# Layer-1 entry of a Perceiver kernel reordered, head 0's splits spread out, and half of the denominator sums moved to GpSimd

## What was changed

Four things are changed. The order of the pieces' splits while head 0 runs: one piece behind each unit and one behind each step instead of two behind each step, the last piece behind the last chunk, its high part by ScalarE instead of VectorE; the split of head 1's key weights goes behind the keys of step 6 instead of ahead of its scores. At layer 1's entry the load of the second group's weights is issued ahead of the queries' copies. The own keys are masked ahead of the loop; their scores are taken at the end of step 1's chunk of keys, and their softmax is done in step 2 between the row maxima instead of at the end of step 1. GpSimd adds the two halves of a chunk together (`join_halves`), and TensorE then sums one tile for each pair of heads instead of two.

```diff
@@ -115,7 +115,7 @@
...
     PIECES, PIECE = 16, 1024
     UNITS = H // 2
-    DVE_HIGH = (3, 7, 11, 15)
+    DVE_HIGH = (3, 7, 11)
     act_high = [i for i in range(PIECES) if i not in DVE_HIGH]
@@ -437,12 +437,9 @@
...
                 if u == 0:
                     keys_high(0, 0)
-                    splits(0)
-
-            def splits(u):
-                for i in (2 * u + 2, 2 * u + 3):
-                    if i < PIECES:
-                        high(i)
+                    high(2)
+                elif u < UNITS - 1:
+                    high(2 * u + 1)
 
@@ -485,8 +482,8 @@
...
                 if ahead:
                     keys_high(*ahead)
-                if has_scores and not has_values:
-                    splits(ch + 1)
+                if has_scores and not has_values and ch < NCH - 1:
+                    high(2 * ch + 4 if ch < NCH - 2 else PIECES - 1)
                 if has_values and ch + 1 < NCH:
@@ -557,11 +554,6 @@
...
                 nc.vector.tensor_tensor(lo, part, hi.bitcast(F32), ALU.subtract).then_inc(low_done, 1)
 
-            def splits(u):
-                for i in (2 * u + 2, 2 * u + 3):
-                    if i < PIECES:
-                        split(i)
-
             def unit(u):
@@ -573,7 +565,9 @@
...
                     keys_low(0, 0)
                     squares_split(0, 0)
-                    splits(0)
+                    split(2)
+                elif u < UNITS - 1:
+                    split(2 * u + 1)
 
@@ -585,7 +579,7 @@
...
                         nc.vector.tensor_tensor(pt_lo[:, q, :], t_ps[:, q, :], pt_hi[:, q, :].bitcast(F32),
                                                 ALU.subtract).then_inc(ptlo_done, 1)
-                if ahead and ch == NCH - 2 and following(h, NCH - 1):
+                if ahead and ch == NCH - 2 and following(h, NCH - 1) and has_values:
                     split_wk(h + 1)
@@ -609,6 +603,8 @@
...
                     nc.vector.tensor_reduce(negmax[:], chunk_max[:], AX_X, ALU.max,
                                             negate=True).then_inc(max_done, 1)
+                if has_scores and not has_values and ch == NCH - 1:
+                    split(PIECES - 1)
                 if has_values and ch == NCH - 1:
@@ -627,8 +623,10 @@
...
                     keys_low(*ahead)
                     squares_split(*ahead)
-                if has_scores and not has_values:
-                    splits(ch + 1)
+                if has_scores and not has_values and ch < NCH - 2:
+                    split(2 * ch + 4)
+                if has_scores and not has_values and ch == NCH - 2:
+                    split_wk(h + 1)
                 if has_values and ch == NCH - 1:
@@ -1269,6 +1267,7 @@
...
     HALVES = [2 if m % NCH < NCH - 1 else 1 for m in range(N)]
     ADDED = [2 * sum(HALVES[:m]) for m in range(N + 1)]
+    JOINED = [2 * HALVES[:m].count(2) for m in range(N + 1)]
     with ExitStack() as ctx:
@@ -1328,8 +1327,8 @@
...
         shift_chain, shift_ready, change_ready, factor_done = map(
             t.sem, ("shift_chain", "shift_ready", "change_ready", "factor_done"))
-        s_done, exp_done, v_used, halves_done, sums_used = map(
-            t.sem, ("s_done", "exp_done", "v_used", "halves_done", "sums_used"))
+        s_done, exp_done, v_used, halves_done, halves_joined, sums_used = map(
+            t.sem, ("s_done", "exp_done", "v_used", "halves_done", "halves_joined", "sums_used"))
         total_scaled, total_done, norm_chain = map(t.sem, ("total_scaled", "total_done", "norm_chain"))
@@ -1376,12 +1375,14 @@
...
             sp.dma_start(affine[:], T["affine_k1"]).then_inc(const_loaded, 16)
             sp.dma_start(bv, T["bv1"].to_broadcast([P, HID])).then_inc(bv_loaded, 16)
+            sp.wait_ge(w_ready, 1)
+            load_weights(1)
             for place, part, made_by in ((0, q_high, high_made), (2, q_low, low_made)):
...
                     sp.dma_start(place_of_head(place, j), part[j * HD:(j + 1) * HD]).then_inc(q_landed, 16)
             for n in range(N):
-                if n % NCH == 0 and n // NCH + 1 < NG:
+                if n > 0 and n % NCH == 0 and n // NCH + 1 < NG:
                     sp.wait_ge(w_ready, n // NCH + 1)
@@ -1423,6 +1424,13 @@
...
                                             probs[:, first % SLOTS, :], probs[:, (first + 2) % SLOTS, :],
                                             ALU.add).then_inc(halves_done, 1)
+
+            def join_halves(m):
+                pool.wait_ge(halves_done, ADDED[m + 1])
+                for pair in range(2):
+                    joined = halves[:, (4 * m + pair) % SUMS, :]
+                    nc.gpsimd.tensor_tensor(joined, joined, halves[:, (4 * m + 2 + pair) % SUMS, :],
+                                            ALU.add).then_inc(halves_joined, 1)
 
@@ -1446,6 +1454,7 @@
...
                 if 0 <= m < N and HALVES[m] == 2:
                     add_halves(m, 1)
+                    join_halves(m)
 
@@ -1621,15 +1630,15 @@
...
                 u = m // SPAN
                 pe.wait_ge(halves_done, ADDED[m + 1])
+                at_least(pe, halves_joined, JOINED[m + 1])
 
...
                                             source[rows, j % 2 * S:(j % 2 + 1) * S], start=start, stop=stop)
 
-                for half in range(HALVES[m]):
-                    for j in range(HG):
-                        last = add(j, slice(0, P), halves[:, (4 * m + 2 * half + j // 2) % SUMS, :],
-                                   first_of_span(m) and half == 0, last_of_span(m) and half == 1)
+                for j in range(HG):
+                    last = add(j, slice(0, P), halves[:, (4 * m + j // 2) % SUMS, :],
+                               first_of_span(m), last_of_span(m) and HALVES[m] == 2)
                 for b in range(2 * HALVES[m], TPC):
@@ -1663,9 +1672,9 @@
...
                     if n == 1 and i == 2:
                         turn_own_keys()
-                    if n == 1 and i == 4:
+                    if n == 1 and i == 7:
                         own_scores()
-                    if n == 2 and i == 5:
+                    if n == 2 and i == 6:
                         turn_own_probs()
@@ -1825,8 +1834,8 @@
...
                 if n == 1:
                     own_keys()
+                if n == 2:
                     own_exps()
-                if n == 2:
                     copy_own_probs()
@@ -2051,6 +2060,7 @@
...
             heads_normed(2, ps[:, OUT, :], 2, own_k_normed)
             own_values_masked()
+            own_keys_masked()
             for n in range(STEPS + 3):
@@ -2065,23 +2075,20 @@
...
                     if k in (1, 2) and closed >= 0 and closed % NCH == 0:
                         (normalise, add_normed)[k - 1](closed // NCH)
+                    if n == 2 and k in (1, 3):
+                        own_softmax(k // 2)
                     if n == 3 and k in (4, 5):
...
                 if order.closes(p):
                     split_shifts(p // SPAN)
-                if n == 1:
-                    own_keys_masked()
-                    own_softmax(0)
                 if 0 < n < N:
...
                 if 0 < n < N:
                     keys_normed(n)
-                if n == 1:
-                    own_softmax(1)
                 if order.closes(p):
```

## What the kernel has to compute

```python
# layer 0: 16 heads of 128, x: 256 x 512, ctx: 4096 x 256
q = rmsnorm((ln(x) @ Wq).reshape(B, Sq, H, D), gq)
k = rmsnorm((ctx @ Wk).reshape(B, Skv, H, D), gk);  v = ctx @ Wv
x = x + softmax(q @ k.T / sqrt(D)) @ v @ Wo
...
# layer 1: 16 heads of 32; the last 16 rows of ctx ("own" keys below) have weights of their own
q = _ln((x @ Wq + bq).reshape(b, s1, H, HD), qn_w, qn_b)
k = _ln((y_main @ Wk + bk)...);  v = (y_main @ Wv + bv)...
k_dca, v_dca = ...(y_dca @ Wkv_dca + bkv_dca)...        # 16 rows
ctx = attn(q, k, v) + attn(q, k_dca, v_dca)
x = x + ctx @ Wo + bo
```

## Where the time went without the edit

| | us |
|---|---|
| profiled execution, its time | 1811.09 |
| its span | 1809.4 |
| PE (matmul) busy | 1681.6 (93%) |
| DVE busy | 1173.7 (65%) |
| ACT busy | 1158.7 (64%) |
| POOL busy | 442.5 (24%) |
| 1200 to 1600 us: POOL waiting for `cross_k_lo` of ACT (L1705) | 183.3 |

### Its profile

The page is one execution under the profiler, slowest core; times in us unless marked ns, Lnnn a source line. Parts: engine busy times, 40 slices in busy tenths (PEclk is TensorE's granted clock), DMA queues, the critical chain, the costliest instruction groups (busy, mean ns, idle before and its releaser), DMA issues. The chain is left out here.

```text
span 1809.4 us, 32655 instructions
## 1 busy us (share of the span) xinstructions
PE 1681.6 (93%) x10484; PEld 1307.5 (72%) x10484; DVE 1173.7 (65%) x2760; ACT 1158.7 (64%) x2331; POOL 442.5 (24%) x334
## 2 busy tenths in 40 slices
PE   7899999999999999999989999979999999986667
PEld 6588888888888888888875846457777777543344
DVE  5767777667777677777630521566777777518986
ACT  5788888788888788888850411136666666526834
POOL 1111211112122121221200000025545564510830
PEclk9999999999999999999999999989999999986558
DMA  5300000000000000000026033032222222540000
GB/s 202 101 1 7 6 3 6 6 3 6 6 3 6 6 3 6 6 3 3 4 97 243 1 125 143 16 89 69 70 67 73 71 68 64 196 153 30 1 1 12
DMA packets 54418, 89.41 MB, mean 49 GB/s; under 512 B 9633, under 2 KB 19369, under 8 KB 53682
## 3 DMA queue, kind: packets, MB, share of 16 engines
q1 hardware_dynamic: 53746, 87.65, 15.8%
q10 hardware_dynamic: 576, 0.52, 0.1%
HBM read 60.88 MB, written 0.52 MB: 34 GB/s over the span
## 5 line engine op out<-in xcount | busy, mean ns | idle before, releaser
L344 PE MATMUL cross_pc_ps<-layer_ctx_hl,cross_pt_hi 128*128 128x512 f32 x1024 | 369.8, 401 | 1.5 <-DVE cross_pt_lo L586 1.4
L669 POOL TENSOR_TENSOR cross_squares<-cross_squares 64x512 f32<-64x512 f32 x128 | 165.6, 1293 | 735.5 <-ACT cross_squares L451 735.5
L346 PE MATMUL cross_pc_ps<-layer_ctx_hl,cross_pt_lo 128*128 128x256 f32 x1024 | 286.7, 280 | 0.0
L603 DVE CUSTOM_DVE_ANT_0 cross_probs<-cross_s_ps,cross_rrms 128x512 f32<-128x512 f32 x256 | 166.7, 689 | 121.5 <-ACT cross_rrms L463 118.2
L586 DVE TENSOR_TENSOR cross_pt_lo<-cross_t_ps,cross_pt_hi 128x512 fp32r<-128x512 f32 x256 | 177.1, 692 | 102.0 <-ACT cross_pt_hi L481 95.2
L1972 DVE TENSOR_REDUCE cross_chunk_max<-cross_ps 128x1 f32<-128x512 f32 (+1 forms) x256 | 172.2, 686 | 85.8 <-PE cross_ps L1567 83.8
L344 PEld LDWEIGHTS cross_pc_ps<-layer_ctx_hl,cross_pt_hi 128*128 128x128 f32 x1024 | 192.7, 188 | 46.1 <-ACT cross_pt_hi L481 1.6
L481 ACT ACTIVATE cross_pt_hi<-cross_t_ps 128x512 fp32r<-128x512 f32 x256 | 152.2, 595 | 110.5 <-PE cross_t_ps L333 110.5
L1719 ACT ACTIVATE cross_probs<-cross_ps 128x512 f32<-128x512 f32 x256 | 145.6, 596 | 85.2 <-PE cross_ps L1597 78.8
L346 PEld LDWEIGHTS cross_pc_ps<-layer_ctx_hl,cross_pt_lo 128*128 128x128 f32 x1024 | 193.4, 189 | 4.1
L470 ACT ACTIVATE cross_probs<-cross_probs,cross_negmax 128x512 f32<-128x512 f32 x256 | 182.9, 715 | 1.9 <-DVE cross_rowsum L615 1.9
(11 more groups left out here) (395 smaller groups left out, 3493.2 us busy)
## 6 DMA issues: line engine op xcount, KB each, us to landing
cross_stacks<-cross_k_hi SPq DMA_DIRECT2D x256, 64.0 KB, 2.0
cross_stacks<-cross_k_lo SPq DMA_DIRECT2D x128, 64.0 KB, 2.0
queries_wq<-in_wq SPq DMA_DIRECT2D x4, 1024.0 KB, 7.1
queries_raw<-in_ctxT SPq DMA_DIRECT2D x8, 512.0 KB, 5.3
queries_raw<-in_ctx SPq DMA_DIRECT2D x8, 512.0 KB, 4.3
layer_rows_w<-in_wo SPq DMA_DIRECT2D x4, 1024.0 KB, 9.0
layer_wide_w<-in_wq_s SPq DMA_DIRECT2D x4, 1024.0 KB, 13.0
layer_rows_w<-in_wo_s SPq DMA_DIRECT2D x1, 4096.0 KB
```

Source lines behind the costliest of these rows:

```text
L344: nc.tensor.matmul(pc_ps[:, q, :], pt_hi[:, q, cols], ctx_hl[:, tile, :], start=(tile == 0), stop=False)
L346: last = nc.tensor.matmul(pc_ps[:, q, 0:CD], pt_lo[:, q, cols], ctx_hl[:, tile, 0:CD], start=False, stop=(tile == NT - 1))
L603: nc.vector.tensor_tensor_reduce(out=probs[:, ch, q, :], in0=s_ps[:, q, :], in1=rrms[:], scale=1.0, scalar=LOWEST, op0=ALU.mult, op1=ALU.m ...
L669: nc.gpsimd.tensor_tensor(squares[:, 0, :], squares[:, 0, :], squares[:, 1, :], ALU.add).then_inc(added, 1)
```

## Expected

TensorE was taken to set the pace in layer 1's loop, with stalls at its entry and in head 0. Gains of 6 (joins) + 7.5 (entry) + 4 (head 0) = 17.5 us gave about 1794 us, range 1784 to 1804.

## On the chip

New time over old: 0.9904, so faster.

The kernel after takes 1793.45 us (median; 1791.86 to 1797.28) where the kernel before took 1811.88 us beside it. The ratio is 0.9904 with a 95% interval of 0.9891 to 0.9916, so about 18.4 us are gone. The profiled execution after took 1791.86 us, its span is 1790.1 us (1809.4 before), and the mean granted clock over the span is 0.952 (0.948 before).

A forecast was written before the change was run, and what follows sets the result against it.

The forecast's parts named there:

- The entry: At layer 1's entry, TensorE's stalls of 4.48 and 4.60 us shrink with the load early and softmax moved: 7.5 us gained.
- The fear that the softmax would burden step 2: At layer 1's entry, softmax's 3 us or so go into step 2, where VectorE is also busy.
- The joins: In layer 1's loop, halved sums gain 0.5 us in 16 steps and lose 0.2 us in 12: 6 us gained.
- The other side, 1819 us: In layer 1's loop, joins delay VectorE and TensorE 0.8 us in all 32 steps, 25 us more; chance of slower 0.03.
- Head 0: In head 0, TensorE's 3.95 us idle behind VectorE's splits moves away; with some lower clock avoided, 4 us gained.

## Looking back

### Why the total was right and two of its three terms were not

The kernel became 18.4 us faster (1811.88 to 1793.45 us) mainly because TensorE no longer stands idle at layer 1's entry: with the entry's part of the change made alone the kernel took 1801.48 us instead of 1811.91, 10.4 of the 18.4 us. The order of the splits in head 0 alone gave 5.1 us, the joins with the halved sums alone 3.7 us; the three add up to 19.2 us, so no effect of one part on another is seen beyond the intervals. The prediction, 1794 us, came from 7.5 + 4 + 6 = 17.5 us.

**The entry, 7.5 us predicted, 10.4 measured: right mechanism, too small.** Two stalls of TensorE, 4.48 and 4.60 us, became 2.00 us for the copies of the key stacks and 0.64 us for row maxima: 6.4 us, a little less than the 7.5 us put. The fear that the softmax would burden step 2 cost 0.46 us. What the term left out is the clock behind the stalls. Before, the stretch from 1180 to 1190 us, in which TensorE stood idle for 4.48 us, had a granted clock of 0.73 on average (between its levels of 1.2 and 2.4 GHz), and a later step of the loop, in which nothing was changed, 0.81; with the entry changed alone these are 0.92 and 1.00. So the own keys' scores took 1.95 us instead of 3.65, and two later steps of the loop came out 0.6 and 1.2 us shorter. These three alone are 3.5 us. (The run's interval, 6.7 to 14.0 us, would still allow 7.5; its trace, in which the first steps take 70.40 us instead of 80.90, does not.) In the whole change the first steps gained 9.7 us: there the step behind the second turn of keys took 12.52 us at a granted clock of 0.73, where with the entry's change alone it took 11.77 us at 0.86. The prediction's range had allowed for low clock that does not vanish.

Which part of the entry's change does it is not one or the other. The early load of the weights alone gave 7.7 us and the moves alone 8.9 us, each removing the stall ahead of the own scores in its own way: the load ends VectorE's wait, the moves take the own keys' mask out of that wait's shadow. The load alone leaves a 3.62 us stall behind the softmax, the moves alone a 3.76 us stall for copies queued behind the weights.

**The joins, 6 us predicted, 3.7 measured: both sizes of the sum were off.** The prediction put 16 steps at 0.5 us gained and the 12 that rescale at 0.2 us lost, which is 5.6 us, rounded up. The sums fell from 1.07 to 0.64 us a chunk, and the steps without a rescale won 0.42 to 0.44 us each and not 0.5. Of the rescaling steps, eleven can be measured. Eight of them did lose 0.2 us (12.36 to 12.55 us), but the three that also hold the reciprocals of a group lost 0.72 us each (12.76 to 13.48). With these sizes the same sum gives about 3 us (an estimate that lets the twelfth rescaling step lose 0.2 us); 1.1 us of the difference are the light steps, 1.5 the rescaling ones. With the joins left out, and nothing else (a kernel whose denominators lack the second halves), the rescaling steps took 12.14 and 12.55 us; so the joins themselves cost 0.41 us in eight steps and 0.94 us in three, 6.1 us of the traces, and without them the kernel was 8.3 us faster than before rather than 3.7. The cause is VectorE: its subtraction with both inputs in SBUF took 0.82 us beside a join and 0.41 us without, and in the three heavy steps an eight-column one took 1.11 us instead of 0.17 and TensorE waited 0.94 us more for it. TensorE never waited for GpSimd itself.

Even without joins the rescaling steps won only 0.22 us of the 0.43 us that TensorE saves in them: there it waited 0.35 us for the next row maxima, before the change 0.17 us. The prediction had put the whole saving in these steps as lost to VectorE's work ahead of those maxima; half of it was.

**The other side, 1819 us, did not come.** It was that the joins hold up VectorE by 0.8 us in every one of 32 steps (only 28 have a join). They do hold it up, by 0.41 to 0.94 us, but in the 11 of 27 steps measured where a short subtraction with two SBUF inputs stands on the path beside them, and this the prediction's own sum had in it, at a smaller size. The row maxima, which read PSUM, kept 0.69 us in the median with and without GpSimd at work, as did the keys' scaling, which has one input in PSUM (0.69 us beside the join in the step shown). The Trainium skill's page "SBUF — State Buffer", section "Who interferes with whom", says that a VectorE instruction with two SBUF inputs contends with a GpSimd instruction that reads SBUF, while one with at most one SBUF input, outside certain modes, does not. The traces agree: 0.82 and 0.41 us for the one, 0.69 us throughout for the other.

**Head 0, 4 us predicted, 5.1 measured alone, within its interval of 3.4 to 6.9.** The 3.95 us wait of TensorE on VectorE is gone, and three of four short waits for queries with it; a wait of 1.92 us on ScalarE stands in its place. How far the gain lasts can't be read from single traces. In that of the whole change layer 0's cross attention ends 2.5 us earlier, in that of head 0's part alone 4.5 us, and in six traces with head 0 as before this point lies anywhere from 942.1 to 946.1 us. Behind it, in the output projection and the feed-forward of layer 0, the trace of the whole change is another 3.4 us faster (27.5 us instead of 29.2 and 5.7 instead of 7.4), at a granted clock of 1.00 where the trace before had 0.94 and 0.83 in parts of it. No line of the change touches that code, and the execution alone can do this: with the own keys' moves at layer 1's entry as the only change, it took the same 205.9 us from the last matmul of values to layer 1's first, where other kernels with no change ahead of layer 1 took 209.3 or 210.2. With one trace for each kernel it stays open how often each comes; the medians hold all of them.

So that the total came within 1 us was in part luck: a term that was 2.9 us too small and one that was 1.1 us too small stood beside one that was 2.3 us too large, though by the runs' intervals alone only the joins' term is off; the entry's is off by its trace. The sum of the single parts is 0.8 us above the whole, within what their intervals allow.

### What to carry to other kernels

Moving adds from a busy TensorE to an idle GpSimd is not free even when GpSimd has the time: look in the timeline for VectorE instructions with both inputs in SBUF that run beside the new work and stand on the path, and count each as not ending before the GpSimd instruction that it meets (the eight-column subtraction ended 0.03 us after the first add of the join, the one of 256 columns 0.3 us after it). A stall of TensorE can be worth more than its idle time where the granted clock behind it is below 1.00: add what the matmuls right behind it, and those in the next steps, lose at the lower level (3.5 us here behind stalls of 9.1 us). Where two causes hold up the same stall, each fix alone may bring most of the gain, so their worths must not be added.

### What was not expected of the hardware

A VectorE subtraction of eight columns, 0.17 us by itself, took 1.11 us beside a GpSimd add of 512 columns (1.29 us), since it met the add at its start: how long the short instruction takes depends on how much of the long one is left. It is not always VectorE that waits: where its subtraction of 512 columns from SBUF (`cross_w_lo`, 0.67 us) and a GpSimd add began within 0.01 us of each other, the subtraction kept its time and the add took 1.83 us. And the granted clock in code that was not touched differed between traces enough to move 3.4 us, 0.83 against 1.00 in the feed-forward of layer 0; a kernel with no change ahead of that code showed the same, so that a difference of this size in one trace says nothing by itself on a part of a change.
